# Ten softmax batches of up to 40 spans instead of twelve of up to 32, in a graph layer

### What is the reference?

```python
h = x @ Wn.T + bn
e = edge_attr @ We.T + be
a = leaky_relu(sum((h[src] + e) * attn, -1), 0.01)
m = segment_max(a, dst)
a = exp(a - m[dst])
a = a / (segment_sum(a, dst)[dst] + 1e-16)
out = relu(segment_sum(h[src] * a[..., None], dst))
return layernorm(x + out, eps=1e-5)
```

### What does the change do?

Five batches of 40 spans take the place of six of 32; the three batches of 24 become one of 24 and one of 32, and the last has 25 spans in place of 17. Four batches (five before) after the first run at the shorter spacing BRISK. The batch buffers get 40 rows, and the functions of the plan follow the new list; `gathered_to` does not use it.

```diff
-BATCHES = [16, 16, 24, 24, 24] + [32] * 6 + [17]
+BATCHES = [16, 16, 24, 32] + [40] * 5 + [25]
 NB = len(BATCHES)
 START = [sum(BATCHES[:k]) for k in range(NB + 1)]
 BMAX = max(BATCHES)
-EVEN = slice(5, 11)
+EVEN = slice(4, 9)
...
-PACE = [None] + [BRISK] * 5 + [CALM] * (NB - 6)
+PACE = [None] + [BRISK] * 4 + [CALM] * (NB - 5)
 DONE = [-1] + [first_use(START[k]) - LEAD_M - PACE[k][-1] for k in range(1, NB)]
```

### What does the profiler show before the change?

One profiled execution on the slowest core, in us unless ns is written; L12 is line 12 of the kernel. 1 busy time (PEld: TensorE's weight loads), 2 busy tenths in 40 slices (PEclk: granted clock), 3 DMA queues, 4 the chain that ended last, 5 costly groups with the idle time before them and its releaser, 6 DMA issues.

```text
span 641.3 us, 12918 instructions
## 1 busy us (share of the span) xinstructions
PE 593.1 (92%) x3406; PEld 534.1 (83%) x3406; DVE 587.0 (92%) x2492; ACT 499.7 (78%) x1143; POOL 438.6 (68%) x402
## 2 busy tenths in 40 slices
PE   5889299899999999999999999999999999999990
PEld 4777298789889888899899989989999999999990
DVE  6997689999999999999999999999999999889872
ACT  5722155689799788899899989999989999998762
POOL 5677777887887778778788878867877731125432
PEclk9999999999999999999999999999999999999996
DMA  8999462268778678787778788778877876669633
GB/s 267 326 353 224 123 211 57 80 196 251 240 235 255 214 238 243 223 249 250 233 247 243 243 251 246 238 243 252 243 231 235 248 226 194 190 188 317 212 126 127
DMA packets 127952, 143.73 MB, mean 224 GB/s; under 512 B 13958, under 2 KB 116492, under 8 KB 127878
## 3 DMA queue, kind: packets, MB, share of 16 engines
q1 hardware_dynamic: 111558, 116.34, 57.9%
q0 software_dynamic: 15488, 26.19, 14.7%
q10 hardware_dynamic: 832, 0.35, 0.2%
HBM read 106.57 MB, written 51.63 MB: 247 GB/s over the span
## 4 chain that ended last, share of the span: by engine, by line
PE 58%; DVE 15%; POOL 11%; issue 8%; DMA 3%; ACT 1%; ACTq 0%; POOLq 0%; DVEq 0%
PE R L1092 35%; PE A L1082 17%; POOL G L761 8%; DVE X L1472 4%; DVE junk L1187 3%; DVE stats L1478 3%; DVE M L1436 2%; PE R L998 2%; POOL rstd L786 2%; PE pC L1047 2%; DMA cont_dram<-X 1%; DMA c_lin<-c_out 1%; DMA dsw<-in_src,win_i 1%; PE pC L991 1%; PE A L991 0%
## 5 line engine op out<-in xcount | busy, mean ns | idle before, releaser
L1092 PE MATMUL R<-WT,AT 128*128 128x256 f32 x1564 | 401.8, 384 | 6.2 <-ACT AT L913 5.5
L761 POOL DMA_INDIRECT G<-in_x,srcidx x313 | 330.5, 1056 | 94.9 <-issue 78.9
L1092 PEld LDWEIGHTS R<-WT,AT 128*128 128x128 f32 x1564 | 275.8, 191 | 35.0 <-ACT AT L913 8.2
L1082 PE MATMUL A<-M,G 128*128 128x160 f32 x1252 | 222.8, 301 | 0.7 <-DVE M L1436 0.7
L1082 PEld LDWEIGHTS A<-M,G 128*128 128x128 f32 x1252 | 205.3, 191 | 17.0 <-DVE M L1436 0.8
L922 ACT ACTIVATE R<-bn_all,has_col 128x256 f32<-128x256 f32 x391 | 187.0, 479 | 35.8 <-DVE X L1472 34.6
L928 ACT ACTIVATE X<-X,nmr,rstd 128x256 f32<-128x256 f32 x358 | 210.1, 588 | 5.0 <-DVE nmr L1513 5.0
L1472 DVE SCALAR_TENSOR_TENSOR X<-R,X 128x256 f32<-128x256 f32 x391 | 159.9, 409 | 18.5 <-PE R L1092 17.2
L913 ACT COPY AT<-A 128x320 f32<-128x320 f32 x313 | 131.2, 419 | 45.8 <-PE A L1082 34.1
L1478 DVE BATCH_NORM_STATS2 stats<-X 128x6 f32<-128x256 f32 x391 | 160.3, 410 | 0.0
L786 POOL TENSOR_TENSOR rstd<-var_e,power 128x16 f32<-128x16 f32 (+3 forms) x29 | 76.1, 2624 | 82.3 <-DVE var_e L1507 82.0
(11 more groups left out here) (155 smaller groups left out, 258.9 us busy)
## 6 DMA issues: line engine op xcount, KB each, us to landing
X<-in_x SPq DMA_DIRECT2D x97, 512.0 KB, 5.3
out<-X SPq DMA_DIRECT2D x97, 512.0 KB, 3.8
X<-in_edge_attr SPq DMA_DIRECT2D x21, 320.0 KB, 7.0
ea_own<-in_edge_attr SPq DMA_DIRECT2D x18, 320.0 KB, 5.9
G<-in_x,srcidx POOLq DMA_INDIRECT x313, 3.9
X<-in_L_gnn_Wn SPq DMA_DIRECT2D x1, 256.0 KB
X<-in_x SPq DMA_DIRECT2D x1, 256.0 KB
out<-X SPq DMA_DIRECT2D x1, 256.0 KB, 3.9
```

The lines of the kernel that those rows point to most:

```text
L761: pool.indirect_dma_start(G[:, g % RG, :], None, x, bass.IndirectOffsetOnAxis(ap=srcidx[:, g:g + 1], axis=0), bounds_check=N - 1, oob_is_e ...
L1082: mm = pe.matmul(A[g % 2][:, c * SPAN:(c + 1) * SPAN], G[:, g % RG, c * P:(c + 1) * P], M[:, g % MR, :], start=True, stop=True)
L1092: mm = pe.matmul(projected(t), AT[:, c, at:at + P], WT[:, c, :], start=False, stop=(c == KC - 1), skip_group_check=True)
```

### What were the times without the change?

| | |
|---|---|
| time, median of 3 | 642.72 us (641.0 to 642.86) |
| the profiled execution | 643.01 us, its span 641.3 us |
| busy over the span | TensorE 593.1, VectorE 587.0, ScalarE 499.7, GpSimd 438.6 us |
| chain of waits that ended last, whole span | PE 58%, DVE 15%, POOL 11%, issue 8% |
| waits on VectorE, 80 to 263 us | 3.1 us for GpSimd's roots, 1.9 us for TensorE, none listed for a gather |
| PE busy in 350 to 600 us | 50.00 of each 50 us |
| VectorE, eleven softmax groups of six batches, 270 to 600 us | 24.1 us busy, records overlap a little |

### What did the forecast say?

VectorE was taken to bound the kernel up to about 263 us, then TensorE, with late gathers deciding. 643 us plus 33 of stalls, less about 5 absorbed, gave 671 us, range 652 to 684.

### What happened to the run time?

The edit cost 5.7% of the run time.

The kernel with ten batches takes 678.35 us (median of 4, 676.35 to 679.94), that before 642.38 us in the runs beside it: ratio 1.0569, 95% interval 1.0551 to 1.0587. That is slower by 36.0 us.

What follows compares the result with a forecast made beforehand.

Steps and rivals of the forecast that it cites:

- Who bounds the stage: Up to about 263 us VectorE bounds the kernel, busy 29.68 of 30 us, with no slack.
- What larger batches ask for: 128 spans must be scored at step 94, before 115; the plan of gathers stays, so fewer spans lie ready at roots.
- The length of one turn: Root 2.9 us, one to four gathers at 1.31 us, landing 3.9 us: 8 to 12 us in all.
- The sum of the waits: VectorE stalls of about 2 to 7 us for roots of steps 52 to 132, some 3 behind: 33 us.
- What is given back: About 5 us taken off for what TensorE's stage and the removed batches absorb.
- The other side: If gathers land well ahead, only saved turns and a VectorE batch count: about 640 us; chance of faster 0.06.

### Why was the prediction right?

The main cause of the measured 36.0 us (642.38 to 678.35 us) is a loop of waits between VectorE and GpSimd, in the stage up to about 365 us: GpSimd's root of 16 variances waits for VectorE, the next gathers stand behind the root in GpSimd's program, and VectorE waits for those gathers before it can score the next four spans. With the root taken of ones, so that GpSimd no longer waits for VectorE there, the changed kernel took 644.82 us; with the gathers planned further ahead, 647.13 us; and the twelve old batches with gathers held back by 10 spans took 684.06 us.

- **Who bounds the stage.** The prediction said that VectorE has no slack up to about 263 us (the stage's end before), so that most of each wait counts. Right: VectorE waited 39.7 us for gathers and the time grew by 36.0 us. Its busy time fell from 587.0 to 582.7 us, so it lost nothing to more work.
- **What larger batches ask for.** It said that 128 spans, not 115, must be scored at step 94 of the main loop, while the plan of gathers stays, so that the lead, the spans gathered but not yet scored, falls at the roots of this stage from between 13 and 18 to between 2 and 7. Right, and it is the place of the larger batches and not their size: with only the early batches changed (two of 40 rows) the kernel took 679.14 us, with only the late ones (three of 40 rows) 644.17 us.
- **The length of one turn.** It put root, four gathers and landing at 8 to 12 us. Nearly right: one turn in the trace shows 12.3 us from the variances at 245.4 us to the scores at 257.7 us. The root took 3.31 us, the last of four gathers went out 4.38 us after the first, and it landed 4.37 us later, where the prediction took 3.9.
- **The sum of the waits.** Here the prediction was short: 33 us against 39.7. It counted one wait for each root, and these eight waits, for the first group of four gathers that a root held up, came to 32.5 us. The trace shows four more, 7.2 us together, for groups that were put out without a root between them: 1.75 us at 164.3, 2.86 at 207.2, 2.17 at 230.2 and 0.46 at 299.5 us. The term missed is in part the landing, put at 3.9 us for every gather: for the waits at 207.2 and 230.2 us the last gather landed 6.48 and 5.06 us after its issue. At 3.9 us these two waits would have been, as an estimate from these rows, 0.3 and 1.0 us.
- **What is given back.** The prediction took off about 5 us for what TensorE's stage and the removed batches absorb. Measured are 4.3 us less busy time and 4.4 us less waiting for roots, against 4.8 us more waiting for TensorE, so 3.9 us. The removed batches gave more than that, 8.2 us, but the rest of VectorE's busy time grew. So 671 us was forecast and 678.35 came, inside the range of 652 to 684; what it was short by is mainly the sum of the waits.
- **The other side.** It named as the way to a faster end that the gathers land ahead of need, at about 640 us. With only the late batches changed, which saves one batch, no gather was waited for, and the time was still 644.17 us, ratio 1.0033 (1.0021 to 1.0046) to before. So even without the loop, fewer batches brought no gain here. A batch takes about 4 us of VectorE; TensorE was busy for all of the 200 us from 400 to 600 us in that run, so a batch saved there does not show. That this is the whole reason is argued, not shown.

On the gather's landing the profile has a median of 3.7 us for 128 rows of 1 KB, and 3.1 to 6.5 us for those that the chain of waits shows VectorE waiting for. The Trainium skill, "DMA: Bandwidth & Descriptors", section "Anatomy of one DMA — SWDGE (gpsimd) path", fits the time of one DMA from GpSimd as 2.0 us plus its bytes at 436 GB/s; for these 128 KB that would be, as an estimate, 2.3 us. The trace differs, and the measurement decides.

Not tried was to move the roots to another engine. So it is left open what the ten batches would take with the true roots off GpSimd.

### What carries over to other kernels?

Before a batch is made larger, compare when the plan now wants each input with where the transfer that brings it stands in its issuing engine's program, and with what stands ahead of it there. If that is an operation that waits for the very engine that will use the input, too small a lead becomes a round trip (here 12 us in the turn measured, of which the engine was idle for 7.30), and it can return at every such operation. An issuing engine that looks idle (GpSimd was busy 68% before and 64% after) may still be what is late, so read what ended its idle time, not its share.

### What did the runs show of the hardware?

TensorE's granted clock fell behind some of the waits for gathers. Windows after, around VectorE's wait of 7.30 us that ended at 257.73 us (start, end and length; busy time and operations of PE, PEld, DVE, ACT and POOL; then the granted clock, the DMA share and GB/s):

```profile
250.00:258.00 8.00, 3.06 (x16) 2.61 (x16) 0.70 (x3) 1.14 (x3) 6.17 (x7) 0.86 0.63 196
258.00:264.00 6.00, 4.11 (x19) 3.46 (x20) 6.00 (x26) 4.52 (x10) 4.47 (x6) 0.50 0.21 59
```

TensorE stood idle for 6.83 us, and from 258 to 264 us it had a granted clock of 0.50, the lower of its two levels, 1.2 GHz: four matmuls took 2.08 us, where the same four took 1.13 us at 249.98 us. VectorE was busy for all of these 6.00 us, and at 267 us it had waited 1.07 us for TensorE: this much, and not the whole of the slow stretch, shows at VectorE. From 90 to 365 us it waited 1.5 us for TensorE in all, in two waits. Behind VectorE's wait of 5.01 us that ended at 282.43 us, in which TensorE stood idle for 2.61 us, the clock stayed at 1.00. The Trainium skill, "TensorE: Matmul & The Clock Gate", section "HAM oscillation — how this bites in real kernels", tells of waits for data after which the next block of matmuls starts at the lower clock; by that the trace agrees behind the wait of 7.30 us, with 0.50.

A slow clock need not show in the time. From 20 to 60 us the profile after shows a granted clock of 0.50, that of before 1.00, yet the second batch's scores were turned at 87.53 us and before at 88.19 us. Why the clock differed there, ahead of anything that the change touches in the main loop, is not explained.
